# Counting a mask: two 16-bit additions on VectorE ahead of one product, and 44 warm-up products for 56

### Which function is being tuned?

```python
q, k, v = (proj(Wq), proj(Wk), proj(Wv))                 # x: (16, 512, 512) float32, 16 heads of 32
scores = jnp.einsum('bhsd,bhtd->bhst', q, k) * scale
scores = jnp.where(mask[None, None, :, :], -jnp.inf, scores)   # True = masked out
attn = jax.nn.softmax(scores, axis=-1)
out = jnp.einsum('bhst,bhtd->bhsd', attn, v) ...
out = out @ Wo.T
xn = rms_norm(out) * (1.0 + sc) + shift                  # sc, shift from silu(cond) @ Wc.T + bc
return x + int8_matmul(xn, rhs)                          # rows and columns scaled by their absmax
# the mask: 512 x 512 booleans, every row the same: jnp.arange(512) < len, with 384 <= len <= 512
```

### Which lines change?

VectorE adds the mask's four row blocks in two steps, each over pairs of bytes as 16-bit integers (the bytes are 0 or 1, so no byte carries into its neighbour; read as fp8, 0 to 4 are multiples of the smallest number). It stands in VectorE's order after the low parts of `x0` chunk 1 and before that of `Wq` chunk 1. TensorE multiplies one block where it multiplied four, for both counts. The warm-up has 44 products, not 56.

```diff
-WARM_UP = 56
+WARM_UP = 44
...
+        mask_pairs = sb("mask_pairs", [P, 2, S], U8, fs)
+        mask_sums = sb("mask_sums", [P, S], U8, fs)
...
+                def add_mask():
+                    dve.wait_ge(mask_in, 16)
+                    halves = mask8[:, :, :].rearrange("p s n -> p (s n)").bitcast(I16)
+                    pairs = mask_pairs[:, :, :].rearrange("p s n -> p (s n)").bitcast(I16)
+                    nc.vector.tensor_tensor(pairs[:, :], halves[:, 0:S], halves[:, S:2 * S], ALU.add).then_inc(mask_added, 1)
+                    dve.wait_ge(mask_added, 1)
+                    nc.vector.tensor_tensor(mask_sums[:, :].bitcast(I16), pairs[:, 0:S // 2], pairs[:, S // 2:S],
+                                            ALU.add).then_inc(mask_added, 1)
...
                 split_lo("x0", 1)
+                add_mask()
                 split_lo("wq", 1)
...
                 def count_mask():
-                    pe.wait_ge(mask_in, 16)
-                    bytes8 = mask8[:, :, :].bitcast(FP8)
+                    pe.wait_ge(mask_added, 2)
+                    bytes8 = mask_sums[:, :].bitcast(FP8)
                     psum = take(pe, "CNT")
-                    for s in range(ST):
-                        last = nc.tensor.matmul(psum[:, :], ones_b[:, :], bytes8[:, s, :], start=(s == 0), stop=(s == ST - 1))
-                    last.then_inc(cnt_mm, 1)
+                    nc.tensor.matmul(psum[:, :], ones_b[:, :], bytes8[:, :], start=True, stop=True).then_inc(cnt_mm, 1)
                     psum = take(pe, "CNB")
-                    for s in range(ST):
-                        last = nc.tensor.matmul(psum[:, 0:1], bytes8[:, s, LAST], ones_b[:, 0:1], start=(s == 0), stop=(s == ST - 1))
-                    last.then_inc(cnt_mm, 1)
+                    nc.tensor.matmul(psum[:, 0:1], bytes8[:, LAST], ones_b[:, 0:1], start=True, stop=True).then_inc(cnt_mm, 1)
```

More of the change, by code:

```diff
@@ L241, in fast_path @@
             loaded["wo"] = [sem("in_wo")]
+            mask_added = sem("mask_added")
             mask_in, small_in, rhs_in = sem("mask_in"), sem("small_in"), sem("rhs_in")
```

### What did one profiled run look like?

The page is one execution under the profiler, slowest core; times in us unless marked ns, Lnnn a source line. Parts: engine busy times, 40 slices in busy tenths (PEclk is TensorE's granted clock), DMA queues, the critical chain, the costliest instruction groups (busy, mean ns, idle before and its releaser), DMA issues.

```text
span 123.7 us, 3038 instructions; the slowest of 8 cores (120.7 to 123.7 us)
## 1 busy us (share of the span) xinstructions
PE 109.3 (88%) x868; PEld 75.0 (61%) x868; DVE 95.9 (78%) x198; ACT 65.5 (53%) x116; POOL 35.0 (28%) x48
## 2 busy tenths in 40 slices
PE   5999999999999997876987878999999999999900
PEld 5985888587778775464442434455887867765400
DVE  3264869987798999987902479599999999999970
ACT  4527586867004754666096067885262826886500
POOL 6000005408006490000000000016238475238850
PEclk9999999999999999999999999999999999999997
DMA  2989999987100000003999400000000000002664
GB/s 38 235 199 313 341 307 321 316 252 270 53 5 0 0 0 5 0 0 71 328 243 228 158 5 0 5 3 0 0 5 3 3 0 0 0 0 90 252 232 136
DMA packets 7050, 13.66 MB, mean 110 GB/s; under 512 B 746, under 2 KB 1002, under 8 KB 7028
## 3 DMA queue, kind: packets, MB, share of 16 engines
q1 hardware_dynamic: 7028, 13.39, 36.0%
HBM read 11.29 MB, written 2.11 MB: 108 GB/s over the span
## 4 chain that ended last, share of the span: by engine, by line
PE 63%; issue 12%; DVE 8%; DMA 6%; ACT 4%; SPq 1%; DVEq 1%; POOL 1%; ACTq 0%; POOLq 0%
PE banks L233 7%; PE banks L1265 7%; PE banks L235 6%; PE banks L234 6%; DMA mask<-in_mask 6%; PE banks L1295 5%; ACT pr L559 4%; PE banks L1252 4%; PE banks L1237 3%; DVE mx L810 3%; PE banks L1162 3%; PE banks L1213 2%; PE banks L1129 2%; PE banks L1137 2%; PE banks L1136 2%
## 5 line engine op out<-in xcount | busy, mean ns | idle before, releaser
L559 ACT ACTIVATE pr<-banks 128x1024 f32<-128x1024 f32 x16 | 15.5, 1022 | 13.3 <-PE banks L1243 12.2
L810 DVE TENSOR_REDUCE mx<-banks 128x8 f32<-128x1024 f32 x16 | 18.9, 1218 | 3.4 <-PE banks L1213 3.2
L488 POOL TENSOR_TENSOR O_lo<-ou,O_hi 128x256 fp32r<-128x256 f32 x9 | 6.9, 779 | 40.3 <-ACT O_hi L572 40.3
L233 PE MATMUL banks<-wo_hi,O_hi 128*128 128x512 f32 x32 | 13.0, 407 | 0.3 <-DVE O_lo L488 0.3
L234 PE MATMUL banks<-wo_lo,O_hi 128*128 128x512 f32 x32 | 12.7, 396 | 0.0
L235 PE MATMUL banks<-wo_hi,O_lo 128*128 128x512 f32 x32 | 12.7, 396 | 0.0
L1265 PE MATMUL banks<-pr,sums_at 128*32 128x256 f32 x128 | 8.9, 382 | 2.3 <-issue 1.3
L543 ACT ACTIVATE q_hi<-banks 128x512 fp32r<-128x512 f32 x8 | 4.7, 594 | 7.5 <-PE banks L235 7.5
L1252 PE MATMUL banks<-pr,v 128*32 128x512 f32 x64 | 8.5, 599 | 0.1
L577 ACT ACTIVATE sq_junk<-banks 128x512 bf16<-128x512 f32 x8 | 4.7, 593 | 6.9 <-PE banks L235 6.9
L483 DVE TENSOR_TENSOR wq_lo<-wq_raw,wq_hi 128x512 fp32r<-128x512 f32 x4 | 4.3, 1072 | 5.2 <-ACT wq_hi L508 5.2
(11 more groups left out here) (139 smaller groups left out, 273.2 us busy)
## 6 DMA issues: line engine op xcount, KB each, us to landing
x_raw<-in_xT SPq DMA_DIRECT2D x8, 256.0 KB, 8.5
xr<-in_x SPq DMA_DIRECT2D x2, 1024.0 KB, 9.7
out<-xr SPq DMA_DIRECT2D x7, 256.0 KB, 2.1
wq_raw<-in_L_cond_Wq SPq DMA_DIRECT2D x4, 256.0 KB, 7.0
wk_raw<-in_L_cond_Wk SPq DMA_DIRECT2D x4, 256.0 KB, 9.2
wv_raw<-in_L_cond_Wv SPq DMA_DIRECT2D x4, 256.0 KB, 10.1
wo_raw<-in_L_cond_Wo SPq DMA_DIRECT2D x1, 1024.0 KB, 12.5
rhs_raw<-in_L_ffn_rhs SPq DMA_DIRECT2D x1, 1024.0 KB, 7.3
```

The costliest lines, as they stand in the source:

```text
L233: nc.tensor.matmul(out_ap, lhs_hi(k), rhs_hi(k), start=(k == 0), stop=False)
L488: ns.tensor_tensor(O_lo[:, g, tok], ou[b][:, g, tok], O_hi[:, g, tok].bitcast(F32), ALU.subtract).then_inc(o_lo.of(b, i, g), 1)
L559: nc.scalar.activation(pr[:, (n4(b, g) - 1) % 2, heads, :], two_banks("SC", b, g, pair), ACT.Exp, scale=SCALE).then_inc(ex_done, 1)
L810: nc.vector.reduce_max(columns[:, heads, :, c], two_banks("MX", b, c, pair).rearrange("p r (t k) -> p r t k", k=P), AX.X).then_inc(mx_red[ ...
```

### What were the times without the change?

| | before |
|---|---|
| time, median of 3 (lowest to highest) | 126.64 us (126.16 to 127.21) |
| time of the profiled execution | 125.22 us |
| its span, slowest core (all cores) | 123.7 us (120.7 to 123.7) |
| mean granted TensorE clock of the cores | 0.979 to 0.998 |
| PE busy | 109.3 us (88%), 868 products |
| DVE busy | 95.9 us (78%), 198 instructions |
| ACT busy | 65.5 us (53%) |
| POOL busy | 35.0 us (28%) |

### What happened to the run time?

The edit cost 8.0% of the run time.

| | before | after |
|---|---|---|
| time, median (lowest to highest), six executions each | 126.92 us (124.98 to 137.61) | 136.17 us (135.65 to 136.78) |
| ratio after to before, 95% interval | | 1.080 (1.063 to 1.098) |
| span of the profiled execution, slowest core | 123.7 us | 134.4 us |
| spans of its eight cores | 120.7 to 123.7 us | 121.9, 124.1, 133.2, 131.8, 134.4, 132.1, 122.4, 124.7 us |
| mean granted clock of TensorE | 0.979 to 0.998 | four cores 0.979 to 0.994, four 0.813 to 0.828 |

The kernel got slower by 8.0%. A chip of eight cores has executions in which a few cores run TensorE at a lower clock: by their times the kernel before had two of them among its six (137.61 and 136.35 us), which the ratio sets aside, and with the change all six were of that kind.

The account below looks back on a forecast made before the run. TensorE was taken to bound the kernel, held by the mask's transfer. A 0.3 to 0.4 us delay or 0.2 us gain, mostly absorbed at the second batch's input, summed to 0 to +0.2 us: 126.7 us, range 125.8 to 127.8.

Parts of the forecast that it names:

- the query products behind the count would start 0.3 to 0.4 us later, or 0.2 us earlier: After the mask count, TensorE goes on at 11.4 to 11.5 us, 0.3 to 0.4 us later; 0.2 us earlier if 16-bit is fast.
- the two estimates of 1.0 and 0.5 us: VectorE's two mask additions ahead of the count: 0.65 + 0.35 = 1.0 us, perhaps half if 16-bit data goes faster.
- the shorter warm-up brings nothing: Warm-up ends about 1.2 us sooner, first query products start only 0.5 us sooner, and that gain is lost at the mask.
- either shift ends in the waits for the second batch's input near 24.7 us: TensorE idles for the second batch's input until 24.73 us; gains stop there, and most of a 0.4 us delay is taken up.
- The slack: TensorE's waits at 22.97 us and until 24.73 us, claimed to take up most of a 0.4 us delay.
- the lower of two levels, for a dozen products, at 129.0 us: Clock falls in the nearly 2 us gap before the count: 2.7 us added, less slack; not likely, slower by over 1% 0.16.

### Why was the prediction wrong?

**The main cause.** With the change, pairs of cores lose a fifth of TensorE's clock, most of them from about 16 us on, and keep that loss to the end of the execution; the slowest of them sets the time: 136.17 us for 126.92 us. On the slowest core of the profiled execution, core 4, the granted clock is 1.00 up to 14 us and 0.81 from 16 us on, a product of 512 columns takes 0.26 for 0.23 us, and TensorE is busy 122.4 us in place of 109.3 us.

What brings it on is putting VectorE's additions, and TensorE's wait for them, ahead of the count: TensorE stands idle for 1.1 us there in the mean of the eight cores, for 0.34 us before. In what follows an execution "fell" when at least one core's mean clock was under 0.9. Over three runs the changed kernel fell in 19 of 22 executions. On the two chips where it ran beside the kernel before, it fell in 13 of 16, and the kernel before in 6 of 41. With 24 short products of a ones matrix put into the wait, and all else of the change in place, the kernel took 126.12 us and fell in 3 of 12. With only the additions and the wait put into the kernel before, its count and warm-up kept, it took 136.16 us and fell in 5 of 6. On another chip that same kernel took 126.17 us and fell in none of 12; there its mean idle time was 0.51 us, for 1.00 us, and every core of its profiled execution came back to 1.00 by 32 us.

**That the query products behind the count would start 0.3 to 0.4 us later, or 0.2 us earlier.** Near the truth and without weight. The two additions took 0.82 us from start to end, between the two estimates of 1.0 and 0.5 us, and the products behind the count started at 11.09 us on the slowest core, for 11.08 us; in the mean of the eight cores they started 0.1 us later. The estimate of 1.0 us took 16-bit data to cost what fp32 data costs; the rows have 0.42 us for 512 and 0.29 us for 256 elements, so 0.13 us for 256 more, or 0.51 ns per element. The Trainium skill ("VectorE: DVE Perf Modes", "What auto-detection actually checks") states that an operation whose tensors are all 16-bit with step 1 goes at two elements per cycle. The trace agrees in direction: 512 16-bit elements took 0.42 us on VectorE, where an fp32 split of 512 elements took 0.68 us.

**That the shorter warm-up brings nothing.** Right. With only the warm-up cut to 44 products the kernel took 126.04 us, a ratio of 1.003 (0.999 to 1.007) to the kernel before.

**That either shift ends in the waits for the second batch's input near 24.7 us.** Where the clock stays, this holds within a per cent or two: the four cores that kept it in the profiled execution ended at 121.9 to 124.7 us, for 120.7 to 123.7 us before, and the changed kernel with its wait filled by products of ones came out at a ratio of 0.999 (0.995 to 1.003). The slack itself was read too large: on the slowest core of before TensorE idles only 0.19 us between 19.3 and 25 us, less than the 0.4 us of delay that it was to take up. The delay came to 0.1 us only, so this had no weight. On the cores that fell, the stretch shows how little slack there is for a slower TensorE: the chain of core 4 stays on TensorE from 10.85 us to past 28 us, with none of the short waits that the old chain had at 22.97 and 24.73 us.

**The step that failed** is the one that held the clock to be a side issue. The prediction saw the new idle time and named the clock as the way to a slower kernel, but had it fall to the lower of two levels, for a dozen products, at 129.0 us and "not likely". That event exists, and it costs little: when the changed kernel was run once more, a core that idled 2.33 us ahead of its count was at 0.50 from 12.5 to 15 us and at 1.00 from 16 us on, and ended at 124.9 us, where the others that didn't go to 0.81 ended at 122.0 to 124.7 us. What set the time is another event: on the slowest core the clock stays at 1.00 through the idle time and for 5 us behind it, falls to 0.81 under unbroken work, and does not come back. So the price is not 2.7 us for a dozen products but a loss on each product of the 118 us that remain. In numbers: 0.03 us more on each product of 0.23 us is 13%, and TensorE's 77.9 us of the old chain (63% of 123.7 us) would become some 88 us by that, a rough estimate of 10 us. The span grew by 10.7 us, some 2 us of it in a stretch from 60 to 66 us at a clock of 0.51 (an estimate: 6 us at 0.51 in place of 0.81). The step that would have helped: to ask what TensorE's new idle time does to the clock of the work behind it, on eight cores that all run dense fp32 products, and not only to the dozen products next to it.

The Trainium skill ("TensorE: Matmul & The Clock Gate", "Seeing it yourself") describes such a third state: a peak-current limit that takes TensorE to 13/16 of its clock, 1.95 GHz, once three cores of a die run dense products, and holds it while the load lasts. The granted 0.81 agrees, and so does the hold, on every chip but one. Three things differ here. The cores fall in pairs of neighbours, often two of a die while its other two keep a mean clock of 0.94 or more. The kernel before, which has unbroken products on all eight cores, has no fallen core in 35 of 41 executions on the two chips where both kernels ran. And on one chip all cores of a profiled execution are back at 1.00 by 32 us, with 90 us of work ahead. The measurements decide.

**What stays open.** Why waiting makes cores fall isn't settled. It isn't each core's own wait: in one profiled execution two cores fell to 0.81 with 0.17 and 0.00 us of idle time, and one with 2.22 us did not. That the waits bring the cores' dense stretches into a step with each other would fit, but the traces have no common clock for the cores, and nothing was run that shifts them on purpose. Nor is it settled that the idle time as such does it. With the same 24 products of ones behind the wait instead of in it, the kernel fell in 7 of 12 executions, on another chip than the 3 of 12 with them in it, and these counts are too small to tell the two apart. An execution of the changed kernel without fallen cores was seen three times, at 126.91, 128.06 and 127.75 us, against a median of 125.78 us of such executions of the kernel before. In each of the three the lowest mean clock of a core is 0.966 to 0.973, as the core above with its short stretch at 0.50 has it (0.973), so that event would fit a cost of 1 to 2%; these executions weren't traced, and three are few.

### What carries over to other kernels?

On a chip with all cores at work, look at the granted clock of every core and at how often a kernel's executions have fallen cores, before and after a change: two kernels with nearly the same schedule can differ by 8% in that alone. Work taken off TensorE and put on another engine ahead of it can turn busy time into idle time, and here that idle time, about 1 us near the start, cost more than the six products that were saved; with short products put into the wait, fallen executions went from 6 of 8 to 3 of 12 on the same chip. Compare on one chip: the same kernel, with the additions and the wait in it, took 126.17 us on one chip and 136.16 us on another.

### What did the runs show of the hardware?

Chips can differ in how TensorE's clock recovers. On one, every core of a profiled execution went to 0.81 at about 16 us and was back at 1.00 by 32 us, with mean clocks of 0.959 to 0.978, and the kernel before took 125.93 us there; on two others cores either kept a mean of 0.94 or more or fell to 0.81 and had it to the end, short stretches at 0.50 aside. Cores fell 2, 4, 6 or 8 to an execution, and always as whole pairs of neighbours (0 and 1, 2 and 3, 4 and 5, 6 and 7), in all 51 of 160 executions that had fallen cores. A long wait can bring the lower level as well: 2.33 us of idle time were followed by 0.50 from 12.5 to 15 us on one core. And 16-bit additions on VectorE took 0.42 us for 512 elements and 0.29 us for 256, or 0.51 ns for each further element, and TensorE had to wait 0.15 us from the end of the second (10.70 us) to the start of its own product (10.85 us).
